# Edge stage of a graph network: PSUM handed over bank by bank, run sums in four portions, features and picked rows in alternation on TensorE

## The edit

The three banks of a group's PSUM tile are joined, announced and brought out one by one, so the semaphores `joined` and `tv_ok` count banks; ScalarE does it with nine smaller activations in place of three. TensorE takes chunk c of one group's features and then chunk c of the join of the group before, where it had done all four chunks of the one and then of the other. The runs are weighed in four portions of 8 slots (three portions before, the last three groups of a turn), and VectorE sums each portion by itself and then the four sums.

```diff
+    PIECES = R
+    SLICE = RUN // PIECES
+    BANKS = CG * 3 * D // BANK
...
                 def body(i):
                     for p in range(R):
                         n = i * R + p + 1
                         pe.wait_ge(f_in[p], i * 48 + 48)
-                        if not (first(i) and p < 2):
-                            pe.wait_ge(tv_ok, n - 2)
                         for c in range(CG):
...
-                        last.then_inc(mm, 1)
-                        if not (first(i) and p == 0):
-                            join((p - 1) % R, n - 1)
+                            features(p, n, c, first(i) and p < 2)
+                            if not (first(i) and p == 0):
+                                join((p - 1) % R, n - 1, c)
...
+                def free(p, n, c, part, fresh):
+                    if opens(c, part) and not fresh:
+                        pe.wait_ge(tv_ok, (n - 2) * BANKS - (BANKS - 1 - bank(c, part)))
+                def features(p, n, c, fresh):
+                    free(p, n, c, 0, fresh)
+                    nc.tensor.matmul(ps[p % 2][:, c, 0:D], ft[p][:, c * P:(c + 1) * P], wt[:, :],
+                                     start=opens(c, 0), stop=False, skip_group_check=True)
+                    for a, b in in_banks(c, 1, 3):
+                        free(p, n, c, a, fresh)
+                        last = nc.tensor.matmul(ps[p % 2][:, c, a * D:b * D], fe[p][:, c * P:(c + 1) * P],
+                                                we[:, (a - 1) * D:(b - 1) * D], start=opens(c, a), stop=False,
+                                                skip_group_check=True)
+                    if c == CG - 1:
+                        last.then_inc(mm, 1)
+                def join(p, n, c):
+                    if c == 0:
+                        pe.wait_ge(picked, n)
+                        pe.wait_ge(sv_ok, n)
+                    for a, b in in_banks(c, 0, 3):
+                        last = nc.tensor.matmul(ps[p % 2][:, c, a * D:b * D], pick[p][:, c * P:(c + 1) * P],
+                                                win[p][:, a * D:b * D], start=False, stop=True,
+                                                skip_group_check=True)
+                        if (c * 3 + b) % per_bank == 0:
+                            last.then_inc(joined, 1)
...
+                def run_piece(q, k):
+                    nc.vector.tensor_reduce(parts[:, k, :],
+                                            run[q][:, k * SLICE:(k + 1) * SLICE, 0:D].rearrange("p s f -> p f s"), X,
+                                            ALU.add).then_inc(piece_ok, 1)
-                def run_sum(b, n, q):
-                    v.wait_ge(weighed, n)
+                def run_sum(b, n):
+                    v.wait_ge(piece_ok, n * PIECES)
+                    step(v, nc.vector.tensor_reduce(part[:, :], parts[:, :, :].rearrange("p s f -> p f s"), X,
+                                                    ALU.add), part_ok, n)
                     v.wait_ge(old_ok, n)
-                    step(v, nc.vector.tensor_reduce(part[:, :], run[q][:, :, 0:D].rearrange("p s f -> p f s"), X,
-                                                    ALU.add), part_ok, n)
...
-                        if p == 0 and not (isinstance(i, int) and i < SUM):
-                            run_sum(i - SUM, i - SUM + 1, q)
                         if behind and p == 0:
                             run_scores(b, nb, 1 - q, pair * 16 if q else pair * 16 - 16)
+                        if p == 0 and not (isinstance(i, int) and i < SUM):
+                            v.wait_ge(weighed, (nb - 1) * PIECES)
+                            run_piece(q, PIECES - 1)
+                            run_sum(b - 1, nb - 1)
                         if behind and p == 1:
                             run_denominator(b, nb)
+                        if behind and p > 0:
+                            v.wait_ge(weighed, nb * PIECES - PIECES + p)
+                            run_piece(1 - q, p - 1)
                         if p == 2 and not (isinstance(i, int) and i < FETCH):
                             aim(i - FETCH, q)
...
+                def bring(p, n, bank):
+                    part = ps[p % 2].rearrange("p c (t f) -> p (c t) f", t=3)
+                    turned = ftr.rearrange("p c (t f) -> p (c t) f", t=2)
+                    values = msg[0][p][:, :, 0:D]
+                    relus, copies = (
+                        ((((1, 3), (0, 3)), ((0, 0), (1, 1))), (0, 0, 2)),
+                        ((((2, 4), (4, 7)), ((5, 5), (6, 6))), (1, 1, 5)),
+                        ((((7, 7), (9, 9)), ((6, 6), (10, 10))), (2, 3, 8)))[bank]
+                    for (to_a, to_b), (a, b) in relus:
+                        nc.scalar.activation(turned[:, to_a:to_b + 1:2, :], part[:, a:b + 1:3, :], ACT.Relu)
+                    c_a, c_b, a = copies
+                    nc.scalar.activation(values[:, c_a:c_b + 1, :], part[:, a:a + 3 * (c_b - c_a) + 1:3, :], ACT.Copy
+                                         ).then_inc(tv_ok, 1)
...
-                        act.wait_ge(joined, n)
                         if not (first(i) and p == 0):
                             act.wait_ge(prod_ok, n - 1)
-                        for half in range(2):
-                            nc.scalar.activation(ftr[:, :, half * D:(half + 1) * D],
-                                                 ps[p % 2][:, :, (1 - half) * D:(2 - half) * D],
-                                                 ACT.Relu)
...
-                        nc.scalar.activation(msg[0][p][:, :, 0:D], ps[p % 2][:, :, 2 * D:3 * D], ACT.Copy
-                                             ).then_inc(tv_ok, 1)
+                        for bank in range(BANKS):
+                            act.wait_ge(joined, n * BANKS - (BANKS - 1 - bank))
+                            bring(p, n, bank)
                         if not (first(i) and p == 0):
                             store(i, (p - 1) % R, n - 1)
-                        if behind and p > 0:
-                            run_weigh(i - LATE + 1, 1 - q, range((p - 1) * RUN // 3, p * RUN // 3))
+                        if behind and p == 0:
+                            run_weights(i - LATE + 1, (i - LATE) * PIECES)
+                        if behind:
+                            run_weigh(i - LATE + 1, 1 - q, range(p * SLICE, (p + 1) * SLICE))
```

More of the change, by code:

```diff
@@ L1575, in l1_edges_ordered @@
         most, top, fall, corr, wsum, den = (sb(x, [P, HEADS]) for x in ("most", "top", "fall", "corr", "wsum", "den"))
-        part, old = sb("part", [P, D]), sb("old", [P, D])
+        parts, part, old = sb("parts", [P, PIECES, D]), sb("part", [P, D]), sb("old", [P, D])
         ps = [pb(f"ps{p}", [P, CG, 3 * D]) for p in range(2)]
@@ L1583, in l1_edges_ordered @@
         (at_f_ok, aimed, off_ok, score_ok, most_ok, top_ok, under_ok, weight_ok, wsum_ok, den_ok, state_ok, old_ok,
-         weighed, part_ok, block_ok) = (
+         weighed, weighed_tail, piece_ok, part_ok, block_ok) = (
             sem(x) for x in ("at_f_ok", "aimed", "off_ok", "score_ok", "most_ok", "top_ok", "under_ok", "weight_ok",
-                             "wsum_ok", "den_ok", "state_ok", "old_ok", "weighed", "part_ok", "block_ok"))
+                             "wsum_ok", "den_ok", "state_ok", "old_ok", "weighed", "weighed_tail", "piece_ok", "part_ok", "block_ok"))
         idx_in, f_in, t_in, got, put, stored = (
@@ L1616, in body @@
                         if not first(i):
-                            hold(sp, joined, n - R, passed_sp)
+                            hold(sp, joined, (n - R) * BANKS, passed_sp)
                         base = sp.value_load(m.bases[0:1, ds(n - 1, 1)], min_val=0, max_val=N)
@@ L1652, in fetch_behind @@
                     if not (isinstance(i, int) and i < SUM):
-                        hold(g, part_ok, i - FETCH - 1, passed)
+                        hold(g, piece_ok, (i - FETCH - 1) * PIECES, passed)
                     fetch(i - FETCH, q)
@@ L1670, in _ @@
                 for b in range(T - FETCH, LAST_BLOCK + 1):
-                    g.wait_ge(part_ok, b - 1)
+                    g.wait_ge(piece_ok, (b - 1) * PIECES)
                     fetch(b, b % 2)
@@ L1689, in in_banks, with bank @@
                     return zip([a] + cut, cut + [b])
[L1691 to L1700, removed]
+                def bank(c, part):
+                    return (c * 3 + part) // per_bank
+                def free(p, n, c, part, fresh):
[22 more added lines that the diff above has]
+                            last.then_inc(joined, 1)
                 def body(i):
@@ L1705, in body @@
                         pe.wait_ge(f_in[p], i * 48 + 48)
-                        if not (first(i) and p < 2):
-                            pe.wait_ge(tv_ok, n - 2)
                         for c in range(CG):
[L1709 to L1714, removed]
-                        last.then_inc(mm, 1)
-                        if not (first(i) and p == 0):
```

(65 more changed lines are left out.)

## The program it belongs to

```python
src_vec = concatenate([node_feature[node_i], stf], axis=1)
tgt_vec = concatenate([node_feature[node_j], ef, et], axis=1)
q = relu(src_vec @ Wq + bq).reshape(-1, N_HEAD, D_K)
k = relu(tgt_vec @ Wk + bk).reshape(-1, N_HEAD, D_K)
v = (tgt_vec @ Wv + bv).reshape(-1, N_HEAD, D_K)
att = sum(q * k, axis=-1) * SCALE
m = segment_max(att, node_i);  e = exp(att - m[node_i])
denom = segment_sum(e, node_i)
msg = ((e / denom[node_i])[:, :, None] * v).reshape(-1, OUT_DIM)
out_emb = segment_sum(msg, node_i)
```

## Baseline

| what | value |
|---|---|
| median of 3 runs | 4584.89 us (4579.14 to 4642.22) |
| profiled execution, its span | 4585.18 us, 4583.5 us |
| granted TensorE clock, whole span | 0.811 |
| edge stage: first features start, last join starts | 1869.3 us, 4049.5 us |
| in the stretch 2600 to 3600 us: PE, PEld busy | 817.85, 533.69 us |
| same stretch: DVE, ACT, POOL busy | 665.23, 490.14, 722.29 us |
| same stretch: granted clock, DMA share | 0.77, 0.76 |

### One profiled run, no edit

How to read it: one execution, slowest core, us unless ns; L and a number is a source line. 1 busy time by engine, 2 the same in 40 slices (tenths; PEclk the granted TensorE clock), 3 DMA queues, 4 the chain that set the end, 5 groups by cost and what they waited for, 6 DMA issues and landing times. The chain is left out here.

```text
span 4583.5 us, 76007 instructions
## 1 busy us (share of the span) xinstructions
PE 3669.7 (80%) x15511; PEld 2500.2 (55%) x15511; DVE 3184.0 (69%) x7621; ACT 2090.6 (46%) x5506; POOL 2529.0 (55%) x2708
## 2 busy tenths in 40 slices
PE   4787787776979995688878888888888888829995
PEld 2566566564459993455555555555555555514443
DVE  4777777776867775356666666666666676679996
ACT  1666666665734443124445545454444545520001
POOL 2777777774011113676667777777777777731110
PEclk8878778787989997777777877777777777769997
DMA  6777777775834443677777777777777777748772
GB/s 162 193 191 190 194 189 192 193 193 182 323 119 131 130 130 117 178 230 227 217 224 228 240 224 240 223 241 228 232 241 222 242 223 238 234 137 333 302 305 86
DMA packets 538298, 953.73 MB, mean 208 GB/s; under 512 B 132321, under 2 KB 336354, under 8 KB 525154
## 3 DMA queue, kind: packets, MB, share of 16 engines
q0 software_dynamic: 115040, 475.92, 32.8%
q1 hardware_dynamic: 344738, 362.52, 28.4%
q10 hardware_dynamic: 78464, 114.72, 6.9%
HBM read 772.44 MB, written 180.39 MB: 208 GB/s over the span
## 5 line engine op out<-in xcount | busy, mean ns | idle before, releaser
L687 POOL DMA_INDIRECT firsto_gs<-ta,firsto_idx x784 | 768.7, 980 | 308.7 <-issue 221.6
L1639 POOL DMA_INDIRECT msg_s<-edgeso_msg,edgeso_to x784 | 768.2, 980 | 284.6 <-issue 229.6
L1632 POOL DMA_INDIRECT edgeso_rows<-tn,edgeso_idx x784 | 754.1, 962 | 247.0 <-issue 236.2
L1709 PE MATMUL edgeso_ps<-edgeso_wt,edgeso_ft 64*128 64x128 f32 x1568 | 474.5, 391 | 355.2 <-ACT edgeso_msg L1874 336.7
L1697 PE MATMUL edgeso_ps<-edgeso_win,edgeso_pick 128*128 128x384 f32 (+2 forms) x2352 | 697.4, 458 | 57.3 <-DVE edgeso_msg L1811 57.3
L1712 PE MATMUL edgeso_ps<-edgeso_we,edgeso_fe 128*128 128x256 f32 (+1 forms) x1960 | 742.6, 491 | 0.0
L1855 ACT ACTIVATE edgeso_run<-edgeso_run,edgeso_weight 128x64 f32<-128x64 f32 x2944 | 716.7, 345 | 0.0
L1709 PEld LDWEIGHTS edgeso_ps<-edgeso_wt,edgeso_ft 64*128 64x128 f32 x1568 | 294.7, 234 | 683.8 <-issue 565.4
L1869 ACT ACTIVATE edgeso_ftr<-edgeso_ps 128x512 f32<-128x512 f32 x392 | 210.0, 579 | 983.1 <-PE edgeso_ps L1697 983.1
L1697 PEld LDWEIGHTS edgeso_ps<-edgeso_win,edgeso_pick 128*128 128x128 f32 x2352 | 496.4, 242 | 221.6 <-issue 144.9
L1776 DVE TENSOR_REDUCE edgeso_part<-edgeso_run 128x128 f32<-128x4096 f32 x49 | 383.1, 7818 | 121.7 <-issue 61.5
(11 more groups left out here) (262 smaller groups left out, 5817.3 us busy)
## 6 DMA issues: line engine op xcount, KB each, us to landing
shared<-edgeso_msg ACTq DMA_DIRECT2D x196, 260.0 KB
firsto_keyrow<-rowf SPq DMA_DIRECT2D x196, 256.0 KB
shared<-firsto_h ACTq DMA_DIRECT2D x196, 256.0 KB
second_h<-shared SPq DMA_DIRECT2D x98, 512.0 KB, 4.8
thirdo_h<-shared SPq DMA_DIRECT2D x196, 256.0 KB, 2.6
edgeso_fe<-in_fe SPq DMA_DIRECT2D x196, 256.0 KB
edgeso_win<-tn SPq DMA_DIRECT2D x196, 192.0 KB
firsto_target<-rowf SPq DMA_DIRECT2D x196, 128.0 KB
```

The source lines that it names most:

```text
L687: g.indirect_dma_start(gs[k][:, c, :], None, d.ta, bass.IndirectOffsetOnAxis(ap=idx[k][:, c:c + 1], axis=0)).then_inc(got[k], 16)
L1632: g.indirect_dma_start(rows[p][:, c, :], None, d.tn, bass.IndirectOffsetOnAxis(ap=idx[p][:, c:c + 1], axis=0)).then_inc(got[p], 16)
L1639: g.indirect_dma_start(d.msg_of[0], bass.IndirectOffsetOnAxis(ap=to[p][:, c:c + 1], axis=0), msg[0][p][:, c, :], None).then_inc(put[p], 16)
L1709: nc.tensor.matmul(ps[p % 2][:, c, 0:D], ft[p][:, c * P:(c + 1) * P], wt[:, :], start=opens(c, 0), stop=False, skip_group_check=True)
```

## Measured

Change in run time: -2.8%.

The changed kernel takes 4469.0 us (median of 4 runs, 4463.74 to 4482.09), the kernel before beside it 4590.02 us: a ratio of 0.972 with a 95% interval of 0.964 to 0.980, faster. The profiled execution fell from a span of 4583.5 to 4480.4 us; the edge stage, from the first features to the start of the last join, from 2180.2 to 2075.7 us (1877.3 to 3953.0). So the gain lies in the stage that was changed. The medians differ by 121 us and the profiled executions by 103 us; the runs of the kernel before spread from 4579.14 to 4642.22 us.

The account below looks back on a forecast made before the run. GpSimd's indirect transfers were taken as the bound, about 945 us of 1000 spoken for; 49 turns, each 2.2 us shorter, give 108 us, 100 counted, hence 4485 us, with 4460 to 4555 us in 8 cases of 10.

Parts of the forecast that it names:

- The floor and the sum: Edge stage: GpSimd's untouched transfers fill about 945 us of 1000; only its true waiting, about 118 us, can be gained.
- the 7 us at the scatters: GpSimd's scatters in the edge stage: about 7 us in 1000 counted as true waiting that could be given back.
- The 47 us at the fetch: GpSimd's fetch in the edge stage: about 47 us in 1000 of true waiting for the address VectorE writes.
- TensorE's relief ends as slack: TensorE in the edge stage: ending its 156.2 us in 1000 of waiting for ScalarE only yields new slack.
- The undivided sum of 7.82 us as the obstacle: VectorE's path to the fetch address: the 7.82 us sum stood in it; in portions only about 2 us a group.
- 39 us from a fetch to the next address: VectorE with portions writes the address 39 us after the last fetch, before GpSimd's 33 transfers, 42 us, get there.
- The late address as what had to be cured: GpSimd's fetch waits for VectorE's third-group address; with that wait nearly gone a turn falls from 44.4 to about 42.2 us.
- The rival that was feared, a tighter ring: Joins wait for VectorE's adds; at 12 us a group, 196 times 0.9 us more, 4760 us; slower by over 2%: 0.06.
- ScalarE's smaller activations: ScalarE emptying PSUM: nine smaller activations cost about 1 us more a group, bearable beside 490 us busy in 1000.

## Review

### Why the prediction was right in its time and wrong in the path

The main cause, outright: in the edge stage GpSimd issues 33 indirect transfers in each turn of four groups, and these, at 0.97 us with 0.3 us of issue each, are a floor of 42 us for a turn. The kernel before took 44.4 us because another loop ran a little slower than that floor: TensorE's features wait until ScalarE has emptied PSUM, ScalarE waits for TensorE's join, and the join for VectorE's adds. This loop is called the ring here. The change brought it down to the floor, in two ways of which either did it by itself: with the new hand-over of PSUM by banks alone the kernel took 4464.5 us, with the new schedule of the runs alone (weights made in a turn's first group and not in its second, 8 slots weighed in each of four groups, the scores ahead of the sum, the sum in portions) 4478.2 us, with all of the change 4469.0 us, against 4590.0 us before (ratios of 0.968, 0.971 and 0.972, each against runs of the kernel before beside it). In these three GpSimd's busy time and 0.3 us for each transfer fill 996, 993 and 987 us of 1000, against 945 us before.

The time came out because the floor was right. That the change reached the floor by another way than the one forecast was luck for the prediction.

- **The floor and the sum: right.** The prediction took GpSimd's 744 transfers in 1000 us, with 0.3 us of issue each, as untouched by the change, and its 5.4% of true waiting in a stage of 2180 us as all that could be gained: 118 us, of which it counted 100, for 4485 us. The stage lost 104.5 us, and the kernel took 4469.0 us. One term was misread: the 7 us at the scatters are 22 gaps of at most 0.3 us, so mere issue. The 47 us at the fetch alone are 103 us of the stage, which is nearer to what was lost. With one more small transfer a group on GpSimd the changed kernel took 231 us longer, and its stage 221 of the 244 us that the added rows come to, and GpSimd's transfers then filled 997 us of 1000, so this queue is the limit now.
- **TensorE's relief ends as slack: right for the whole change, wrong as a cause set aside.** After the change TensorE waits 211.3 us in 1000 for VectorE's adds, where before it waited 156.2 us for ScalarE; that is new slack, since GpSimd's queue is the limit there. A wait of the same 211.3 us, with the hand-over by banks and TensorE's new order but the old schedule of the runs, was a loss: that kernel took 4564.7 us. And the prediction gave the gain to the sum in portions, while the hand-over by banks alone, with the sum undivided and TensorE's old order, gave all of it.
- **The undivided sum of 7.82 us as the obstacle: wrong.** With ScalarE's and VectorE's new schedule of the runs, but the sum in one piece of 7.82 us, the kernel took 4477.4 us, and 4478.2 us with the sum divided. The prediction worked out 39 us from a fetch to the next address if the sum is in portions. It is 38.9 us in the changed kernel (median of the stretch), but 38.5 us with the new schedule and the sum in one piece, and 43.4 us before. What went with this schedule is the wait ahead of the sum, 2.6 us in a turn (28.8 + 32.1 us over 23 turns in 1000 us), until ScalarE had weighed its last 11 slots. The prediction had named that wait in passing. Whether its end is the cause is not shown: with the hand-over by banks and the old schedule it went too, to 2.3 us in 1000, and with TensorE's new order added it was 6.7 us while little was gained. Which part of the schedule does it (the scores ahead of the sum, the weights made earlier, 8 slots a group) wasn't taken apart, nor was the sum divided under the old schedule.
- **The late address as what had to be cured: wrong.** With the address written at the start of a turn, where it had come behind the third group, and nothing else moved, the kernel took 4641.3 us, against 4575.1 us for the kernel before beside it. GpSimd's wait at the fetch vanished, and 103.7 us of waiting in 1000 stood at the scatters, where it had been 6.7 us, for VectorE's messages. The wait at the fetch was where GpSimd felt the ring, not what held the kernel. Why it even became 1.5% slower isn't settled; TensorE's waits for VectorE rose from 25.9 to 41.3 us in 1000 there, and its granted clock fell from 0.77 to 0.75.
- **What set the ring's pace.** Four kernels hand PSUM over by whole groups, and in all four TensorE waited 1.74 us for ScalarE in every group, whatever else changed. Each number here is the busy time or wait of the stretch over its groups:

| kernel | groups in 1000 us | granted clock | busy, us a group | waits for ScalarE, VectorE | us a group |
|---|---|---|---|---|---|
| before | 90 | 0.77 | 9.09 | 1.74, 0.29 | 11.1 |
| address early | 86 | 0.75 | 9.41 | 1.74, 0.48 | 11.6 |
| new schedule of runs | 94 | 0.81 | 8.79 | 1.74, 0.11 | 10.6 |
| the same, sum undivided | 95 | 0.80 | 8.75 | 1.74, 0.04 | 10.5 |

  Busy time times clock is 7.0 to 7.1 us in all four: the same work, stretched by the granted clock. From the kernel before to the new schedule with the sum undivided a group lost 0.25 us of waiting for VectorE and 0.34 us of busy time, so more than half of this gain came with the higher clock. What raised the clock stays open: within the four it is higher where TensorE waited less for VectorE, but no run set one of the two by itself, and with the hand-over by banks alone TensorE waited 238.7 us in 1000 for VectorE, was busy for only 761.26 us, and had a clock of 0.82. The Trainium skill, in "TensorE: Matmul & The Clock Gate", section "What's actually happening", describes a clock that is throttled by default and that activity releases. The four rows agree in direction, with 809 to 818 us of busy time at 0.75 to 0.77 and 826 to 831 us at 0.80 to 0.81; the 761.26 us at 0.82 with the hand-over by banks alone do not.
- **The rival that was feared, a tighter ring: real, and hidden.** The prediction's way to the other side was that the join comes to wait for VectorE's adds just after the features end. Without the new schedule of the runs the alternation on TensorE (a chunk of one group's features, then a chunk of the join of the group before) did just that: hand-over by banks took 4464.5 us with TensorE's old order and 4564.7 us with the alternation, 100 us more. With the new schedule the alternation cost nothing that can be seen: 4469.0 us with all of the change.
- **ScalarE's smaller activations:** forecast to cost about 1 us a group. They cost 139.9 + 88.2 us for 94 groups, 2.43 us, where the three of before took 96.4 + 54.5 us for 90, 1.68 us: 0.75 us more, and in the changed kernel neither TensorE nor VectorE waits for them.

### What to carry to other kernels

When an engine's queue is nearly full, add up its instructions with the gaps that mere issue leaves: that floor gave the size of the gain here, but not its cause. A wait just above the floor, such as the one at the fetch, can be where a loop of several engines is felt; here moving that one wait moved the loss elsewhere, while either of two reliefs inside the loop gave all of the distance to the floor (2.2 us a turn), and the two didn't add up. The size of a wait doesn't tell whether it is slack: TensorE's 211.3 us for VectorE stood in the changed kernel and in one that had gained little, and only the fullness of GpSimd's queue told them apart. Ahead of dividing a long instruction, look for the wait in front of it, and try each part of a composite change by itself: of three parts here, one of two was enough, and the third, without the second, took back 100 us.

### What the runs showed of the hardware that was not expected

An indirect transfer costs GpSimd nearly the same time here, however much it moves: 944 ns in the mean for 16 bytes in each partition, 963 ns for the gathers of whole rows, and 986 ns for the fetch of 32 stored messages in each partition, each with 0.3 us to the next. TensorE's granted clock lay between 0.75 and 0.81 in the four kernels in which it did the same work in the same order and had no gap but waits of at most 3.1 us; over a group its busy time differed by 0.66 us (8.75 to 9.41), more than the 0.44 us by which its waits for VectorE did (0.04 to 0.48).
